# A routed-expert kernel: shorter slot rows, per-tile picks without a ring, part of the shared expert in PSUM

**Profile.** The page is one execution under the profiler, slowest core; times in us unless marked ns, Lnnn a source line. Parts: engine busy times, 40 slices in busy tenths (PEclk is TensorE's granted clock), DMA queues, the critical chain, the costliest instruction groups (busy, mean ns, idle before and its releaser), DMA issues.

```text
span 371.0 us, 6400 instructions
## 1 busy us (share of the span) xinstructions
PE 300.7 (81%) x1961; PEld 250.2 (67%) x1961; DVE 249.8 (67%) x663; ACT 201.8 (54%) x431; POOL 156.0 (42%) x120
## 2 busy tenths in 40 slices
PE   0699899798979999898989992099989989998700
PEld 0378665445549898796768882078978889988600
DVE  2498588888375476615898999276766767766515
ACT  1467776798374435236566665145655656655500
POOL 7500015155300152000167888507667567766720
PEclk9999999999989999999999998579999999999955
DMA  5398997002199000400125376226777677877497
GB/s 153 95 344 264 322 328 255 2 0 73 43 300 379 1 2 1 87 0 2 29 79 175 134 239 226 96 64 102 135 122 114 122 123 127 140 127 126 56 226 267
DMA packets 47131, 50.83 MB, mean 137 GB/s; under 512 B 5036, under 2 KB 45420, under 8 KB 47100
## 3 DMA queue, kind: packets, MB, share of 16 engines
q1 hardware_dynamic: 38540, 39.42, 34.1%
q0 software_dynamic: 8560, 11.02, 17.5%
HBM read 28.02 MB, written 22.40 MB: 136 GB/s over the span
## 4 chain that ended last, share of the span: by engine, by line
PE 27%; DMA 21%; DVE 17%; issue 12%; POOL 12%; ACT 9%; POOLq 0%; SPq 0%; DVEq 0%; ACTq 0%
PE bank L1308 22%; DMA sum_d<-y,dest 10%; POOL slots_d L574 9%; DMA slot_rows<-slots_d 6%; POOL sum_d L584 3%; DMA sums_in<-sum_d 2%; DVE kx L972 2%; DVE g_sb L1064 2%; ACT exd L661 2%; ACT up L649 1%; DMA wgath<-in_cond_w,cond_rows 1%; PE bank L1613 1%; PE bank L1422 1%; DVE peak L986 1%; DVE hnorm L929 1%
## 5 line engine op out<-in xcount | busy, mean ns | idle before, releaser
L584 POOL DMA_INDIRECT sum_d<-y,dest x47 | 73.1, 1555 | 45.0 <-ACT y L847 26.5
L574 POOL DMA_INDIRECT slots_d<-rows,slot x32 | 40.0, 1250 | 12.8 <-issue 9.5
L1613 PE MATMUL bank<-consts,slot_rows 128*128 128x128 f32 x94 | 19.6, 292 | 22.1 <-DMA slot_rows<-slots_d 21.9
L1308 PE MATMUL bank<-e_gu_h,e_in_h 128*128 x94 | 35.2, 374 | 1.1 <-DVE e_in_l L1225 1.0
L525 POOL TENSOR_TENSOR ex<-ex,rtotal 128x512 f32<-128x512 f32 x8 | 8.4, 1050 | 56.4 <-DVE rtotal L993 56.4
L1308 PE MATMUL bank<-e_gu_h,e_in_l 128*128 x94 | 30.8, 328 | 0.0
L1308 PE MATMUL bank<-e_gu_l,e_in_h 128*128 x94 | 30.7, 327 | 0.0
L839 ACT ACTIVATE sil<-bank 128x176 f32<-128x176 f32 x47 | 14.9, 318 | 28.1 <-PE bank L1308 28.1
L1613 PEld LDWEIGHTS bank<-consts,slot_rows 128*128 128x128 f32 x94 | 11.1, 145 | 25.3 <-DMA slot_rows<-slots_d 25.0
L847 ACT ACTIVATE y<-bank,wd 128x256 f32<-128x256 f32 x47 | 22.3, 475 | 9.6 <-PE bank L1648 9.6
L1225 DVE TENSOR_TENSOR e_in_l<-bank,e_in_h 128x256 fp32r<-128x256 f32 x47 | 19.6, 417 | 10.5 <-ACT e_in_h L835 10.3
(11 more groups left out here) (274 smaller groups left out, 1036.7 us busy)
## 6 DMA issues: line engine op xcount, KB each, us to landing
slot_rows<-slots_d SPq DMA_DIRECT2D x47, 144.0 KB, 2.5
slots_d<-fill SPq DMA_DIRECT2D x5, 1152.0 KB, 12.2
e_gu<-in_e_gu SPq DMA_DIRECT2D x8, 704.0 KB, 10.3
sum_d<-fill SPq DMA_DIRECT2D x3, 1152.0 KB, 13.9
dnA<-in_e_dn SPq DMA_DIRECT2D x2, 1024.0 KB, 8.1
sums_in<-sum_d SPq DMA_DIRECT2D x2, 1024.0 KB, 6.9
sgu<-in_s_gu SPq DMA_DIRECT2D x10, 128.0 KB
res<-in_x SPq DMA_DIRECT2D x2, 512.0 KB, 4.5
```

The source lines that it names most:

```text
L574: pool.indirect_dma_start(slots_d, bass.IndirectOffsetOnAxis(slot[:, i * TOPK + k:i * TOPK + k + 1], 0), rows[:, i, :], None, bounds_check ...
L584: pool.indirect_dma_start(sum_d[s % SUMS], bass.IndirectOffsetOnAxis(dest[:, s % RING:s % RING + 1], 0), y[:, s % RING, :], None, bounds_c ...
L1308: ins = MM(out, a_, b_, start=start and j == 0, stop=stop and j == len(parts) - 1, **kw)
L1613: ins = TR(bank[2 + s % 2][:, P * k:P * k + P], slot_rows[:, s % RING, P * k:P * k + P], I)
```

**Starting point.**

| what | us |
|---|---|
| median of 3 executions | 372.77 |
| profiled execution's own time | 372.77 |
| its span in the trace | 371.0 |
| scatters into the slot table, first issue to last issue's end | 187.1 to 236.4 |
| last scatter's landing, then the first tile's load | 236.4 to 241.1 |
| loop over 47 slot tiles, first transpose to last scaled result | 241.1 to 343.1 |
| last sums, reading back, adding, storing | 343.1 to 371.0 |

**Computes.**

```python
logits = h @ router_w.T
probs = softmax(logits)
top_vals, top_idx = top_k(probs, 4)
top_vals = top_vals / maximum(top_vals.sum(-1, keepdims=True), 1e-9)
comb = zeros((N, 16)).at[arange(N)[:, None], top_idx].add(top_vals)
y = einsum('eni,eih->enh', silu(g) * u, w_down)      # g, u: h through each expert's gate and up
routed = einsum('enh,ne->nh', y, comb)
shared = (silu(h @ sh_gate) * (h @ sh_up)) @ sh_down
out = x + routed + sigmoid(h @ sh_gate_w) * shared
```

**Modification.** A row of a slot has 256 + 9 elements in place of 256 + 32: four weights, four expert numbers and the token's number. VectorE writes weights and numbers ahead of the slot search; `fill_rows`, the cast of the slot numbers and the one-hot `hot_s` go, and a scan replaces a masked product and sum. All scatters wait for the slot numbers alone. Weight and destination of each tile have a place of their own (`wd`, `dest` by tile, not by ring place). From unit 4 on the shared expert's product (full chunks) overwrites its PSUM bank instead of `s_g`, so TensorE waits for the low part ahead of the bank's next use. VectorE's four `dnA_low` move behind the landing of the first 30 scatters; ScalarE's `keep_in(0)` moves behind all four `dnA_h`; TensorE runs 8 matmuls on data not used afterwards once those 30 have landed.

```diff
-ROW = D + 2 * EXP
+ROW = D + 2 * TOPK + 1
+        def s_product(i):
+            if SHC[i // 2][1] < P:
+                return s_g[0:SHC[i // 2][1], i % 3, :]
+            return bank[(7, 1)[i % 2]][:, :] if i >= S_PSUM else s_g[:, i % 3, :]
...
-            G.tensor_tensor(rows[:, :, D + EXP:ROW], member[:], spread(K["token"], 2, EXP), ALU.mult).then_inc(dest_ready, 1)
+            G.tensor_copy(rows[:, :, ROW - 1], K["token"]).then_inc(dest_ready, 1)
...
+            pool.wait_ge(slot_ready, 1)
             for i in range(TILES):
-                pool.wait_ge(slot_ready, 2 + i // 4)
                 for k in range(TOPK):
                     pool.indirect_dma_start(slots_d, ...
-                A(s_act_h[0:n, f % 3, half(h)], s_g[0:n, i % 3, :], ACT.Copy).then_inc(s_act_hi, 1)
+                A(s_act_h[0:n, f % 3, half(h)], s_product(i), ACT.Copy).then_inc(s_act_hi, 1)
...
                 A(dnA_h[:, 4 * g:4 * g + 4], dnA[:, 4 * g:4 * g + 4], ACT.Copy).then_inc(egu_hi, 1)
-                if g == 2:
-                    keep_in(0)
+            keep_in(0)
...
-                link(V.tensor_tensor(pairs[:], spread(ntile[:], 1, EXP), K["lower_e"].rearrange("p (a b) -> p a b", a=EXP), ALU.mult))
-                link(V.reduce_sum(first[:], pairs[:], AX.X))
+                link(V.tensor_tensor_scan(last[:], ntile[:], ntile[:], 0.0, ALU.add, ALU.max))
+                link(V.tensor_tensor(first[:], last[:], ntile[:], ALU.subtract))
...
-                link(V.reduce_sum(slot_f[:], prod[:].rearrange("p t k e -> p (t k) e"), AX.X))
-                V.tensor_copy(slot[:], slot_f[:]).then_inc(slot_ready, 1)
-            def fill_rows(h):
-                t4 = slice(4 * h, 4 * h + 4)
-                link(V.tensor_tensor(prod[:, t4], hot[:, t4], spread(wts[:, t4], 3, EXP), ALU.mult))
-                V.tensor_reduce(rows[:, t4, D:D + EXP], prod[:, t4].rearrange("p t k e -> p t e k"), AX.X,
-                                ALU.add).then_inc(slot_ready, 1)
+                    V.reduce_sum(slot[:], prod[:].rearrange("p t k e -> p (t k) e"), AX.X).then_inc(slot_ready, 1)
...
-                V.tensor_tensor(pick[:, r], slot_rows[:, r, D:ROW].rearrange("p (a e) -> p a e", a=2),
-                                spread(hot_s[:, s, :], 1, 2), ALU.mult).then_inc(r_pick, 1)
-                if s >= RING:
-                    dve.wait_ge(r_sent[r], ring_count(s - RING))
-                dve.wait_ge(r_pick, 2 * s + 1)
-                V.reduce_sum(wd[:, r, :], pick[:, r], AX.X).then_inc(r_pick, 1)
-                dve.wait_ge(r_pick, 2 * s + 2)
-                V.tensor_copy(dest[:, r:r + 1], wd[:, r, 1:2]).then_inc(r_wd, 1)
+                V.scalar_tensor_tensor(pick[:, r], slot_rows[:, r, D + TOPK:D + 2 * TOPK], who_f[:, s:s + 1],
+                                       slot_rows[:, r, D:D + TOPK], ALU.is_equal, ALU.mult, accum_out=wd[:, s:s + 1])
+                V.tensor_copy(dest[:, s:s + 1], slot_rows[:, r, ROW - 1:ROW]).then_inc(r_wd, 1)
...
-            dnA_low(0)
-            dnA_low(1)
+            dve.wait_ge(scattered[0], 16 * (TILES * TOPK - 2))
+            for g in range(4):
+                dnA_low(g)
             low_in(0)
             for s in range(SLOT_TILES):
                 if s < SLOT_TILES - 1:
                     low_in(s + 1)
-                if s == 0:
-                    dnA_low(2)
-                    dnA_low(3)
...
+                    if i >= 2 + S_PSUM:
+                        pe.wait_ge(s_act_lo, i - 1)
...
+            pe.wait_ge(s_act_ready, 2 * len(SHC))
+            pe.wait_ge(scattered[0], 16 * (TILES * TOPK - 2))
+            for i in range(WARM):
+                MM(bank[0][:, :], ident_b[:], spread(causal_b[:], 1, HEADS), start=True, stop=True)
             turn_in(0)
```

More of the change, by code:

```diff
@@ L34 @@
 WARM = 8
+S_PSUM = 4
 SH = 704
@@ L53, in const_columns @@
                     ("before", P), ("iota_e", EXP), ("tile_edge", TILES),
-                    ("lower_e", EXP * EXP), ("iota_s", SLOT_TILES), ("token", TILES), ("spare", 1), ("low_row", 1)):
+                    ("iota_s", SLOT_TILES), ("token", TILES), ("spare", 1), ("low_row", 1)):
         CONSTS[name] = (at, n)
@@ L80, in constants @@
     put("tile_edge", P * np.arange(TILES)[None])
-    put("lower_e", (np.arange(EXP)[None] < np.arange(EXP)[:, None]).reshape(1, -1))
     put("iota_s", np.arange(SLOT_TILES)[None])
@@ L240, in program @@
         top_f = sb("top_f", [P, TILES, TOPK], at=after("top_i"))
-        wts = sb("wts", [P, TILES, TOPK], at=after("top_f"))
-        hot = sb("hot", [P, TILES, TOPK, EXP], at=after("wts"))
+        hot = sb("hot", [P, TILES, TOPK, EXP], at=after("top_f"))
         prod = sb("prod", [P, TILES, TOPK, EXP], at=after("hot"))
@@ L248, in program @@
         last = sb("last", [P, EXP], at=after("first"))
[L249 to L254, removed]
+        where = sb("where", [P, TILES, EXP], at=after("last"))
+        slot = sb("slot", [P, TILES * TOPK], I32, at=after("where"))
+        hot_t = sb("hot_t", [P, SLOT_TILES, EXP], at=after("slot"))
         who_f = sb("who_f", [P, SLOT_TILES], at=after("hot_t"))
@@ L270, in program @@
         y = sb("y", [P, RING, D], at=after("actT_l"))
-        pick = sb("pick", [P, RING, 2, EXP], at=after("y"))
-        wd = sb("wd", [P, RING, 2], at=after("pick"))
-        dest = sb("dest", [P, RING], I32, at=after("wd"))
+        pick = sb("pick", [P, RING, TOPK], at=after("y"))
+        wd = sb("wd", [P, SLOT_TILES], at=after("pick"))
+        dest = sb("dest", [P, SLOT_TILES], I32, at=after("wd"))
         dnA_l = sb("dnA_l", [P, EXP, D], F32R, at=h_at["dnA"][0])
@@ L304, in program @@
         cond_ready, rms_ready, hn_ready = map(sem, ("cond_ready", "rms_ready", "hn_ready"))
-        bf_ready, zero_set, m_zero = map(sem, ("bf_ready", "zero_set", "m_zero"))
+        zero_set, m_zero = map(sem, ("zero_set", "m_zero"))
         wqkv_hi, wqkv_lo, wu_hi, wu_lo, wg_scaled, wgd_hi, wgd_lo, ab_hi, ab_lo = map(
@@ L324, in program @@
             sem, ("h1T_mm", "h1T_hi", "h1T_lo", "lgT_mm", "lgT_kept", "lg_mm", "lg_ready"))
-        lgx_ready, lge_ready, member_ready, rank_mm, rank_read, slot_ready, who_ready, scattered = map(
-            sem, ("lgx_ready", "lge_ready", "member_ready", "rank_mm", "rank_read", "slot_ready", "who_ready",
-                  "scattered"))
+        lgx_ready, lge_ready, member_ready, rank_mm, rank_read, slot_ready, who_ready = map(
+            sem, ("lgx_ready", "lge_ready", "member_ready", "rank_mm", "rank_read", "slot_ready", "who_ready"))
+        scattered = [sem(f"scattered{r}") for r in range(2)]
         sgu_mm, s_silu_ready, s_act_ready, s_act_hi, s_act_lo, sdn_f, sdn_mm, shared_added = map(
@@ L332, in program @@
         r_sent = [sem(f"r_sent{i}") for i in range(RING)]
-        r_in, r_hi, r_lo, r_gu, r_sil, r_act, r_ta, r_act_hi, r_actT, r_dn, r_wd, r_y, r_pick = map(
-            sem, ("r_in", "r_hi", "r_lo", "r_gu", "r_sil", "r_act", "r_ta", "r_act_hi", "r_actT", "r_dn", "r_wd", "r_y", "r_pick"))
+        r_in, r_hi, r_lo, r_gu, r_sil, r_act, r_ta, r_act_hi, r_actT, r_dn, r_wd, r_y = map(
+            sem, ("r_in", "r_hi", "r_lo", "r_gu", "r_sil", "r_act", "r_ta", "r_act_hi", "r_actT", "r_dn", "r_wd", "r_y"))
         out_ready, stored = sem("out_ready"), sem("stored")
@@ L486, in load @@
                 sp.dma_start(slot_rows[:, s % RING, :], slots_d[s * P:s * P + P, :]).then_inc(r_loaded[s % RING], 16)
-            sp.wait_ge(scattered, 16 * TILES * TOPK)
+            sp.wait_ge(scattered[0], 16 * (TILES * TOPK - 2))
+            sp.wait_ge(scattered[1], 32)
             for s in range(SLOT_TILES):
@@ L511, in _ @@
             G.memset(exd[:], 0.0).then_inc(zero_set, 1)
-            G.memset(fill[:, 0:D + EXP], 0.0).then_inc(zero_set, 1)
+            G.memset(fill[:, 0:ROW - 1], 0.0).then_inc(zero_set, 1)
             pool.wait_ge(cond_ready, 4)
@@ L519, in _ @@
             pool.wait_ge(ld_const, 16)
-            G.tensor_copy(fill[:, D + EXP:ROW], K["spare"].broadcast_to([P, EXP])).then_inc(zero_set, 1)
+            G.tensor_copy(fill[:, ROW - 1:ROW], K["spare"]).then_inc(zero_set, 1)
             def norm(u):
@@ L558, in _ @@
                             ALU.subtract).then_inc(l1_lo, 1)
-            pool.wait_ge(member_ready, 1)
             pool.wait_ge(h1_ready, 4)
-            G.tensor_tensor(rows[:, :, D + EXP:ROW], member[:], spread(K["token"], 2, EXP), ALU.mult).then_inc(dest_ready, 1)
+            G.tensor_copy(rows[:, :, ROW - 1], K["token"]).then_inc(dest_ready, 1)
             pool.wait_ge(sgu_hi, 3)
@@ L570, in _ @@
             pool.wait_ge(dest_ready, 1)
+            pool.wait_ge(slot_ready, 1)
             for i in range(TILES):
-                pool.wait_ge(slot_ready, 2 + i // 4)
                 for k in range(TOPK):
                     pool.indirect_dma_start(slots_d, bass.IndirectOffsetOnAxis(slot[:, i * TOPK + k:i * TOPK + k + 1], 0),
```

(39 more changed lines are left out.)

**Estimate beforehand.** Three stages in a row were taken to set the end: GpSimd's issue of 32 scatters, the loop's start, and the loop paced by TensorE. Gains of 1.5 + 2.5 + 1.5 + 3 = 8.5 us gave 364.5 us, range 359 to 370.

**Effect.** The edit saved 3.0% of the run time.

The changed kernel takes 362.08 us (median of four executions, 360.9 to 362.55), against 372.73 us for the kernel before in the same comparison (372.42 to 374.53). The ratio is 0.970 with a 95% interval of 0.966 to 0.974, so it is faster by 10.7 us. (Each ratio here is to the kernel before, timed beside it.) The profiled execution took 360.9 us, with a span of 359.1 us against 371.0 us.

What follows compares the result with a forecast made beforehand.

Steps and rivals of the forecast that it cites:

- Scatters start earlier: Ahead of the first scatter: the dropped cast and the cheaper search of first tiles take 1.5 us off.
- Scatters less drawn out: Issue of 32 scatters by GpSimd, 49.3 us: less VectorE work on SBUF returns 2.5 us of 8 us.
- The loop's start: Between scatters and loop: low parts (2.27 us) and TensorE's low clock fall into the wait for the last scatters, 1.5 us.
- The loop, 3 us of at most 8: Loop over slot tiles: VectorE's pick loses its 15.4 us wait for sums; the sums' order at three buffers stays; 3 us.
- The way to the other side: Rows of 1,060 bytes start at odd DRAM places; 0.3 us more per scatter adds 10 us, giving about 376 us.

**Why the prediction was right.**

The prediction was 364.5 us, between 359 and 370; 362.08 us were measured. The main cause of the gain is that VectorE's pick of a tile's weight no longer waits for the sum of the tile four places before to land in DRAM: the loop over slot tiles went from 101.8 to 93.8 us in the traces, and with this one wait put back it took 101.5 us and the kernel 366.83 us, 4.8 us above the changed kernel. The second cause is VectorE's work beside the scatters into the slot table: with its operations and their order put back, and with them the order of ScalarE and TensorE at the loop's start, the scatters took 48.4 us as before, changed 43.5 us, and the kernel took 365.24 us.

Term by term:

**Scatters start earlier, 1.5 us: held.** From the start of the membership's reduction to the first scatter it was 9.46 us and is 8.25 us, 1.2 us less. The product that finds the slots took 1.79 us in place of 1.30 us, which took back part of the gain. It now starts 0.04 us behind a subtraction on GpSimd with two SBUF inputs (1.29 us), before it started 0.5 us behind it; that this is why it is longer was not tested.

**Scatters less drawn out, 2.5 us: right in mechanism, 5.0 us measured.** The stage became 5.0 us shorter, from the first scatter's start to the last one's. What a scatter happens to run beside matters, which is why a share of VectorE's work was a poor measure. Keeping the shared expert's products in SBUF again cost 1.3 us of the stage, and not beside the operations concerned: a lag of 0.25 us made four later scatters meet other operations in another phase (1.34 to 1.90 us each in place of 0.98 to 1.28 us). Another 2.1 us was the thirtieth scatter, 3.09 us in the kernel before, beside the low parts of the down weights, and 0.98 us now. Moving the low parts is not what freed it: with the loop's start put back as before it took 0.98 us too, and the low parts, which come about as long after the first scatter as before, drew out the last scatter (3.10 us). This part of the gain was thus only shifted behind the stage, where about half of it was paid; without it the stage gained 2.9 us. The rest, some 1.6 us, goes with the one-hot and the row filling that left VectorE; these were put back only together with the other two, so their part is a remainder and not measured alone. The Trainium skill, page "SBUF — State Buffer", section "Who interferes with whom", says that a VectorE instruction with two SBUF inputs contends with a GpSimd instruction that reads SBUF, and one with at most one SBUF input, outside VectorE's 2-port modes, does not. The traces agree in these places: the last scatter took 2.03 us beside low parts with two SBUF inputs and 0.99 us without them, and in the changed kernel a scatter at 222.83 us took 0.98 us beside additions that read PSUM. They do not show that every such instruction draws a scatter out: two scatters took 0.98 us beside splits with two SBUF inputs.

**The loop's start, 1.5 us: wrong.** The forecast was that the low parts and the low clock both fall into the wait for the last scatters; this step failed. From the last scatter's start to the first scaled result it took 14.6 us in place of 13.2 us, 1.2 us of the difference ahead of the first transpose. The low parts fell on the last scatter, which took 2.03 us in place of 0.99 us. And the eight matmuls ran at the granted clock of 0.50, behind 6.6 us without any matmul, then TensorE stood still for 2.2 us until the first rows came, and the clock stayed at 0.50 for 6.7 us more; before it was 5.1 us. In the kernel before, the low parts ran beside the first two tiles' gate and up products, at 0.49 us each, and TensorE waited only 0.2 us behind them, so there was little to shorten: from first transpose to first scaled result it was 8.5 us and is 8.7 us. With the loop's start put back as before, the kernel took 362.58 us, not to be told from the changed kernel's 362.08 us; in its trace the way from the last scatter's start to the first scaled result is 1.4 us longer, 1.1 us of it in the last scatter. So in the traces the moves helped a little, by another way than the forecast one. Scatters and loop's start together gained 3.6 us where 4.0 us were forecast.

**The loop, 3 us of at most 8: right in mechanism, too small.** The trace gained 8.1 us, all that was counted as possible. The step that failed is that the three sums' order would keep a part. It did not, inside the loop: GpSimd still waits 9.1 us for sums, but its sends run behind the results without holding TensorE, which now makes most tiles in 2.00 us. Part was given back at the end, where the last sends and reading the sums back took 1.3 us longer. The 2.16 us of work for a tile, busy time over 18 tiles, was also too much: the kernel before already had tiles 2.00 us apart where nothing held them. Over the whole loop its tiles came 2.21 us apart on average, and 2.04 us after the change.

**The way to the other side, longer scatters and loads from rows of 1,060 bytes: did not come.** With rows of 1,152 bytes in the changed kernel the scatters took 43.5 us and the kernel 361.19 us.

The terms summed to 8.5 us and the measurement to 10.7 us. That they lie so near is in part luck: the loop's term and the scatters' were too small, and the loop's start, which was to give 1.5 us, took 1.4 us. The traces have 11.9 us because the profiled execution of the changed kernel was the shortest of its four; that of the kernel with the pick's wait put back was the longest of its five, so the 7.8 us between the two loops (101.5 and 93.8 us) are the upper end of what the wait costs.

**What to carry to other kernels.**

A small result that is kept in a ring ties its producer to whoever frees the ring's place: here a weight and a token's number per row held back the loads of the next tiles, and giving each tile its own place cost a few bytes per tile and brought the largest single part of the gain. While GpSimd issues indirect DMAs on the path that sets the end, look at what VectorE runs beside them: here some operations with two SBUF inputs drew an issue out from 0.98 us to as much as 3.10 us, and additions that read PSUM did not where one ran beside them; and when such work is moved, or the scatters get ahead of it, look at which scatter it falls on next. Take what a tile costs at least from the tiles that nothing held back (2.00 us here), not from busy time over the number of tiles (2.16 us).

**What the runs showed of the hardware.**

An indirect scatter's issue on GpSimd took 0.98 us undisturbed, at 1,060 and at 1,152 bytes a row, and up to 3.10 us beside VectorE's low parts of about 1.2 us each. Not every operation with two SBUF inputs draws one out: beside 5.0 us of splits on 96 partitions in the changed kernel, from 224.84 us, one scatter took 1.57 us and the next two 0.98 us. What decides between them was not settled. But the pattern repeats: the changed kernel and five of the kernels made from it gave the same first four durations to 0.03 us, and with VectorE's order restored all 32 of the kernel before came back.

TensorE's granted clock stayed at 0.50 through eight matmuls in 3.6 us, and for 6.7 us of work after the 2.2 us of standstill behind them; with the loop's start as before, without the eight, it stayed there for 7.5 us, and in the kernel before for 5.1 us. In the kernel with rows of 288 elements it rose to 1.00 at 233.1 us, while the same eight matmuls ran, but after 2.6 us of standstill it fell back to 0.50 at 236.5 us, as the first transposes ran, and stayed there until 243.4 us. Whether the eight matmuls help at all is open; no run here took them away alone.
